# State-space scan in a Mamba and mixture-of-experts kernel: half of the product with B written in place over the spread B row

### What does this kernel compute?

```python
def mamba_block(seq, in_proj_w, conv_w, conv_b, x_proj_w, dt_proj_w, dt_proj_b, A_log, D, out_proj_w):
    ...
    dt = jax.nn.softplus(jnp.einsum('blr,dr->bld', dt, dt_proj_w) + dt_proj_b)
    A = -jnp.exp(A_log)
    def step(h, inputs):
        dt_t, B_t, C_t, u_t = inputs
        dA = jnp.exp(dt_t[:, :, None] * A)
        h = dA * h + (dt_t * u_t)[:, :, None] * B_t[:, None, :]
        y = jnp.einsum('bdn,bn->bd', h, C_t)
        return (h, y)
    ...
    y = ys.transpose(1, 0, 2) + u * D
    y = y * jax.nn.silu(z)
    return jnp.einsum('bld,ed->ble', y, out_proj_w)
...
x = x + _L0_conv_ref(_ln_c(x), ...)          # the Mamba block: 256 inner channels, 16 states
t = _to_tokens(x)
t = t + _L0_ffn_ref(_ln_t(t), ...)           # 8 experts, top 2, and one shared expert
```

### What was edited?

The product is made in two instructions of 384 columns instead of one of 768. The first half goes to one PSUM bank of its own; the second half is written over the bank that holds the spread row, once the first half has been made from it, and is scanned from there. The halves have semaphores of their own (m_dBu0 and m_dBu, m_h0 and m_h). The first product waits for the first scan of the step before, not the second; a wait stands between the two products; the first scan waits for the first product alone. TensorE's step now opens on m_h, the second scan of the step, where it opened on m_dBu, the product: the row's bank is no longer free when the product is made. One bank is left unused.

```diff
-        Yt, Dt = pair[0], pair[2]
+        Yt, D0 = pair[0], bank[4]
...
-        m_dBu, m_h = sem("m_dBu"), sem("m_h_scanned")
+        m_dBu0, m_dBu = sem("m_dBu_half0"), sem("m_dBu")
+        m_h0, m_h = sem("m_h_half0_scanned"), sem("m_h_scanned")
...
-                        after(v, m_h, i)
-                        nv.tensor_tensor(Dt[:, :, 0:T], dtu[k][:, :, :],
-                                         Bb[n % 2][:, 0:T].unsqueeze(1).to_broadcast([P, HALF, T]),
-                                         ALU.mult).then_inc(m_dBu, 1)
+                        after(v, m_h0, i)
+                        Bn = Bb[n % 2][:, 0:T]
+                        dBu = (D0[:, 0:T], Bn)
+                        nv.tensor_tensor(dBu[0], dtu[k][:, 0, :], Bn, ALU.mult).then_inc(m_dBu0, 1)
+                        v.wait_ge(m_dBu0, i + 1)
+                        nv.tensor_tensor(dBu[1], dtu[k][:, 1, :], Bn, ALU.mult).then_inc(m_dBu, 1)
 
                         if behind and n == 3:
                             gate_y(g - 1, (j - 1) % 3)
                         if front and n == 5:
                             residue(g + 1, 1 - k)
-                        v.wait_ge(m_dBu, i + 1)
                         v.wait_ge(m_dA, i + 1)
                         after(v, m_hC, i - HRING + 1)
                         after(v, m_carry, NPAIR * g + (n - HRING) // 2 + 1)
                         for h in range(HALF):
                             init = (h0 if j == 0 else carry)[:, n, h:h + 1]
+                            v.wait_ge((m_dBu0, m_dBu)[h], i + 1)
                             scan = nv.tensor_tensor_scan(hs[:, m, h, :], dA[(NS * j + n) % AHEAD][:, h, :],
-                                                         Dt[:, h, 0:T], init, ALU.mult, ALU.add)
-                        scan.then_inc(m_h, 1)
+                                                         dBu[h], init, ALU.mult, ALU.add)
+                            scan.then_inc((m_h0, m_h)[h], 1)
...
-                        pe.wait_ge(m_dBu, NS * g + n + 1)
+                        pe.wait_ge(m_h, NS * g + n + 1)
```

### What did one profiled run look like?

One profiled execution on the slowest core, in us unless ns is written; L12 is line 12 of the kernel. 1 busy time (PEld: TensorE's weight loads), 2 busy tenths in 40 slices (PEclk: granted clock), 3 DMA queues, 4 the chain that ended last, 5 costly groups with the idle time before them and its releaser, 6 DMA issues.

```text
span 2694.5 us, 27944 instructions
## 1 busy us (share of the span) xinstructions
PE 2387.7 (89%) x7648; PEld 1241.2 (46%) x7649; DVE 1353.2 (50%) x1632; ACT 1025.1 (38%) x2041; POOL 1235.5 (46%) x1086
## 2 busy tenths in 40 slices
PE   5688888888888888886999999999999999999995
PEld 3344444444444444443444444444444444444443
DVE  1899999999999999998131111111111111111112
ACT  3777776776776776773211011111111111111110
POOL 2789888888888889887006000011111111111110
PEclk7999999999999999999999999999999999999997
DMA  4122222222222222222100300313131331331116
GB/s 167 50 63 68 72 69 63 71 69 63 72 69 63 71 69 63 77 69 70 40 24 25 117 23 27 113 23 117 23 117 23 117 117 27 113 117 23 27 24 148
DMA packets 69262, 186.04 MB, mean 69 GB/s; under 512 B 10080, under 2 KB 15304, under 8 KB 66336
## 3 DMA queue, kind: packets, MB, share of 16 engines
q1 hardware_dynamic: 57424, 160.06, 18.3%
q0 software_dynamic: 11728, 24.73, 4.8%
HBM read 158.14 MB, written 26.62 MB: 69 GB/s over the span
## 4 chain that ended last, share of the span: by engine, by line
PE 49%; DVE 31%; issue 10%; DMA 4%; ACT 3%; POOL 2%; DVEq 1%; SPq 0%; POOLq 0%; ACTq 0%
PE pair L1495 28%; DVE WALL L1060 19%; PE single L1507 16%; DVE pair L1046 10%; DMA u<-xrows,gix 2%; PE pair L1477 1%; PE pair L1518 1%; DMA WALL<-yrows 1%; PE single L1518 1%; PE pair L1371 1%; DMA u<-xrows 1%; PE single L1276 1%; ACT WALL L818 1%; DVEq L275 1%; PE pair L1271 1%
## 5 line engine op out<-in xcount | busy, mean ns | idle before, releaser
L1495 PE MATMUL pair<-WALL,z 128*128 (+1 forms) x1952 | 850.3, 593 | 3.0 <-ACT z L880 3.0
L565 POOL TENSOR_TENSOR WALL<-WALL 128x768 f32<-128x768 f32 x384 | 694.4, 1815 | 149.4 <-DVE WALL L1060 101.0
L1060 DVE TENSOR_TENSOR_SCAN WALL<-WALL,carry,pair 128x384 f32<-128x384 f32 x640 | 613.5, 1001 | 21.2 <-DVE pair L1046 6.0
L1495 PEld LDWEIGHTS pair<-WALL,z 128*128 128x128 f32 x1952 | 366.9, 190 | 442.8 <-issue 441.2
L1371 PE MATMUL pair<-WALL,ident 128*128 128x384 f32 x1536 | 555.2, 486 | 1.5 <-DVE pair L1046 1.5
L818 ACT ACTIVATE WALL<-dt,An 128x384 f32<-128x384 f32 x768 | 421.9, 606 | 137.0 <-POOL dt L465 70.5
L1046 DVE TENSOR_TENSOR pair<-dtu,pair 128x768 f32<-128x768 f32 x384 | 368.9, 961 | 53.8 <-POOL dtu L469 16.1
L886 ACT ACTIVATE dt<-pair 128x512 f32<-128x512 f32 x122 | 72.9, 597 | 814.2 <-PE pair L1495 814.2
L1371 PEld LDWEIGHTS pair<-WALL,ident 128*128 128x128 f32 x1536 | 284.5, 191 | 138.0 <-issue 19.1
L1187 DVE SCALAR_TENSOR_TENSOR dtu<-dt,tab,pair 128x512 f32<-128x512 f32 x86 | 64.3, 748 | 549.0 <-ACT dt L886 549.0
L1364 PE MATMUL pair<-S,sel 96*128 96x384 bf16 x384 | 128.0, 334 | 177.1 <-DVE pair L1046 173.8
(11 more groups left out here) (227 smaller groups left out, 2229.3 us busy)
## 6 DMA issues: line engine op xcount, KB each, us to landing
WALL<-crows SPq DMA_DIRECT2D x192, 384.0 KB, 3.5
WALL<-in_L_ffn_w_dram SPq DMA_DIRECT2D x24, 2048.0 KB, 13.8
X<-in_x_dram SPq DMA_DIRECT2D x4, 1152.0 KB, 6.5
xrows<-rows SPq DMA_DIRECT2D x24, 192.0 KB, 3.5
u<-xrows SPq DMA_DIRECT2D x18, 256.0 KB, 2.8
WALL<-yrows SPq DMA_DIRECT2D x4, 1152.0 KB, 16.1
out_dram<-X SPq DMA_DIRECT2D x8, 576.0 KB, 11.1
WALL<-in_L_ffn_sw_dram SPq DMA_DIRECT2D x2, 2048.0 KB, 17.1
```

What stands on the lines that cost most here:

```text
L565: pool.tensor_tensor(hC[m], hs[:, (NS * j + n) % HRING, :, :], Cs[G % 3][:, n % CG, :].unsqueeze(1).to_broadcast([P, HALF, T]), ALU.mult). ...
L1060: scan = nv.tensor_tensor_scan(hs[:, m, h, :], dA[(NS * j + n) % AHEAD][:, h, :], Dt[:, h, 0:T], init, ALU.mult, ALU.add)
L1495: last = mm(bank[2 * w + q][:, :], xT[k][:, r, :], WALL[:, ds(off + (w * RR * I + r * I + q * 512), 512)], start=(r == 0), stop=(r == RR - 1))
```

### How long did it take before?

| | |
|---|---|
| median of three runs | 2693.16 us (2692.11 to 2694.31) |
| profiled execution, its own time | 2696.24 us |
| its span, mean granted TensorE clock | 2694.5 us, 0.981 |
| 600 to 1100 us: PE, DVE, ACT, POOL busy | 413.02, 470.81, 358.58, 435.66 us |
| 1400 to 2694 us: PE, DVE busy | 1255.80, 177.87 us |
| DVE product, start to start, four steps from 802.48 us | 3.11, 3.02, 3.11, 3.02 us |
| PE `spread` waits for the product, 600 to 1100 us | 67.5 us in 67 waits, longest 1.5 us |
| POOL product with C waits for PE `add_y`, 600 to 1100 us | 19.9 us in 10 waits, longest 2.0 us |

### What happened to the run time?

The edit cost 0.56% of the run time.

| | before | after |
|---|---|---|
| median of five runs each | 2694.31 us (2692.11 to 2696.95) | 2709.2 us (2708.98 to 2711.74) |
| ratio to before, 95% interval | | 1.0056 (1.0042 to 1.0071) |
| span of the profiled execution | 2694.5 us | 2707.5 us |
| scan stage, first product to last | 1194.9 us | 1206.8 us |

The account below looks back on a forecast made before the run. The prediction took VectorE to bound the scan stage, busy 470.81 of 500 us. A gain of 2.7 us a chunk less waits of 1.9 left 0.8, 18 us in all: 2675 us, between 2635 and 2718.

Parts of the forecast that it names:

- waits of 1.9 us a chunk: Scan stage: the gating at step 3 late by 1.4 us a chunk, plus about 0.5 for GpSimd's dt·u.
- The gain: Scan stage: dividing the product saves 0.17 us a step, 2.7 a chunk, 65 us in 24 chunks.
- The step time: VectorE's scan step: falls from about 3.06 us to 2.89 with the product in two parts.
- its five terms: VectorE's step, two product parts and two scans with one wait left: 0.54 + 0.04 + 0.46 + 0.92 + 0.92 = 2.89 us.
- The gating's wait: Step 3: TensorE's adding, before 1.1 us ahead of the gating, comes 0.8 to 1.8 late; 1.4 us a chunk taken.
- The wait of the first product: GpSimd's dt·u, before 2.8 us ahead of its reader on VectorE, may come late, by about 0.5 us a chunk.
- two roads: Ways to delay GpSimd's dt·u: dt's product on TensorE and the freeing of the ring of four, both 2 us later.
- The other road: GpSimd's ring of four is freed 2 us later; GpSimd already waits 2.0 us at step 4.
- The rival: Late TensorE holds nearly full GpSimd at step 4, both waits grow to 2 us: about 2720 us; slower: 0.25.
- The harmless part: TensorE's step opens about 1.9 us later, but the row for step n+2 has a whole step to arrive.

### Why was the prediction wrong?

The prediction forecast 2675 us (2635 to 2718) and a faster kernel; the kernel took 2709.2, which is 0.56% slower. It set a gain of 65 us from the divided product against waits of 1.9 us a chunk, 46 in 24 chunks. The runs show a gain of 47 against waits of 61. Both terms were mis-sized, each to the side of a faster kernel: the gain was read too large, one wait was put at about half of what it measured, and a third wait, at step 5, stood in no term.

**The main cause.** TensorE's step opens behind both scans instead of behind the product, about 1.9 us later, and VectorE then waits for what that step makes. With TensorE's step opened at the product again, and only the writers of the row's bank held back, the otherwise unchanged kernel took 2648.6 us and had none of these waits. The kernel before with nothing but the late opening took 2727.7 us instead of 2693.5. The waits of VectorE in the changed kernel, over the whole span (us in total, times, longest), are those of a chunk's first product for dt·u from GpSimd, of the gating of y at step 3 for TensorE's adding, and of the residue of B at step 5 for ScalarE's copy of TensorE's projections:

```profile
DVE pair L1049 <- POOL dtu L470: 38.5, 23, 17.8
DVE yd L1014 <- PE pair L1374: 28.8, 23, 1.5
...
DVE Rm L1007 <- ACT dtr L694: 19.4, 18, 7.8
```

Less the kernel's first wait of each kind (17.8 and 7.8, which the kernel before has too) that is 20.7, 28.8 and 11.6 us, together 61; the changed kernel and the one with the early step are 60.6 us apart. The gain of the divided product is what is left when the waits are taken away: the scan stage of the kernel whose TensorE opens early took 1148.1 us, that of the kernel before 1194.9, so 47. The balance, 14 us slower, is near the 11.9 by which the stage grew and the 14.9 of the medians.

**The step time was right.** A product in two parts and two scans, issued with one wait among them, was to take 2.89 us (its five terms add up to 2.88); it took 2.87, in starts 0.57, 0.47, 0.92 and 0.91 us apart.

**The gain was over-read.** It was taken as 0.17 us a step from a step of 3.06 and multiplied by all 384 steps: 65 us, where 47 were there. The 3.06 came from four steps in the middle of the kernel. From gating to gating the chunks before took 50.43 us in the middle, but 49.3 in the first and last images, where the scans start 0.04 us behind the product at every step and not 0.12 at every other one. The first and last images are written out and the middle runs in a loop with its wait counts in registers; that this makes the difference was argued and not tried. With the divided product and the early step most of the difference is gone: its chunks take 47.5 to 47.8 us in the outer images and, but for one of 51.7, 47.9 to 48.3 in the middle. So dividing gave 1.7 us a chunk in the outer images and 2.3 in the middle, where 2.7 were forecast for every one; 11 of the 18 us too many lie in the outer images.

In the traces a VectorE operation that waits for nothing recent starts about 0.09 us ahead of the end of the one before it, and one that waits for it 0.03 behind: operations of 542 ns start 0.45 us apart without such a wait and 0.57 apart with one. The Trainium skill, VectorE: DVE Perf Modes, section The DRAIN you can't avoid, says that the next operation does not start until the pipeline is empty, and that one which is not held starts earlier; the traces show such earlier starts. The same section says that eight copies took the same time with a semaphore behind each as with one behind the last, so that the semaphore costs nothing extra there. Here the wait cost 0.12 us a step, and the measurement decides.

**The gating's wait was sized right.** The prediction took 1.4 us a chunk for it; it was 28.8 over 23, so 1.25.

**The wait of the first product was mis-sized.** It was put at 0.5 us a chunk and was 20.7 over 22, so 0.94. Of the two roads that were named for it, the late product for dt on TensorE is the one that the trace shows. In the chunk read, that product starts 17.74 us behind the gating where it was 15.05 before, and GpSimd's dt·u 38.11 behind it where it was 35.46: the delay is whole at TensorE and grows no further. ScalarE waits for that product, and GpSimd for ScalarE:

```profile
810.89 0.91 PE L1321 MATMUL single<-dtr,Wd 8*128 8x384 f32 x2
...
811.90 0.58 ACT L704 ACTIVATE absx<-single,db 128x384 f32<-128x384 f32 x1 [1.46 <-PE single L1321]
...
819.52 1.82 POOL L460 TENSOR_TENSOR dt<-absx,onex 128x768 f32<-128x768 f32 x1 [0.88 <-ACT absx L714]
...
831.26 1.80 POOL L470 TENSOR_TENSOR dtu<-dt,u 128x768 f32<-128x768 f32 x1
```

The other road, GpSimd held at step 4 until its ring of four comes free, is in the trace too (up to 4.6 us where it was 2.0), but in this chunk GpSimd has made it good by the time of dt, where it stands idle again.

**The wait at step 5 was missed.** It was in no term: 11.6 us. At step 5 VectorE takes the residue of B from what ScalarE copies after TensorE's projections of step 3. Before, that had slack. The late step took the slack, and the clock took the rest: as the gating holds back the scans, TensorE is idle for 2.88 us ahead of step 3, the granted clock falls to 0.50, and the projections take 2.77 instead of 1.46 us. With three matmuls of constants put into that gap the clock stayed at 1.00, the projections took 1.46 us, this wait shrank to 1.4 us in total and the kernel took 2697.1 us. So keeping the clock up in that gap gave back 12 of the 15 us. The Trainium skill, TensorE: Matmul & The Clock Gate, section What's actually happening, says that the throttled state is the default and activity releases it; the trace agrees, with the clock at 0.50 behind 0.12 us of matmuls in 3 us.

**The rival came nearer in time than in cause.** As the way to a slower kernel the prediction gave GpSimd held at step 4 by the late TensorE until both waits grow to 2 us a chunk, and 2720 us. The time came out three quarters of the way from the forecast to that figure, but the two waits stayed at 1.25 and 0.94, and the hold did not carry the second. That the time lies near it is partly luck: the smaller gain and the wait at step 5 made it up.

**The harmless part was harmless.** No product of VectorE in the changed kernel waits for the spread row, though it is spread two microseconds later.

**What stays open.** With the gating moved one step later the kernel took 2675.9 us; there the wait at step 5 stayed at 10.1 us though the clock had not fallen. ScalarE had waited for the projections 23 times in the changed kernel and, past its first chunk, never here, so its own order of work holds the copies back; no kernel with that order changed was run. Why the scans start later in the middle images, and the chunk of 59.0 us in the kernel with six extra matmuls, are not explained.

### What carries over to other kernels?

When a buffer's release moves behind an engine's next work, look at what else hangs on that event: here one wait stood for "the row's bank is free" and also for "TensorE may start its step", and only the first had to move. Split such a wait before you pay for it, and place it directly ahead of the instruction that writes the buffer. Before a bank is saved by writing in place, time the version that spends it: the product divided into two banks of its own, with TensorE's step opened early, took 2606 us, 103 less than the changed kernel and 42 less than in place with an early step.

Multiply a gain per step only by steps that were looked at: compare the first, the middle and the last chunk. And a sum of waits should list every consumer of the delayed engine, with its slack before; the one left out here had a slack that was never read.

### What did the runs show of the hardware?

- Two VectorE operations of 542 ns on 384 columns start 0.45 us apart when the second waits for nothing recent, and 0.57 apart when it waits for the first. Over 384 steps that is an estimate of 46 us; the two fastest kernels here, which differ in it, are 42 us apart, and the faster has 10 us of other waits on VectorE that the slower has not.
- An idle stretch of 2.88 us on TensorE was followed by a granted clock of 0.50 over 3 us, and 2.10 us of matmuls that nobody reads, put into that stretch, kept it at 1.00 and made the kernel faster by 12 us.
- A float32 matmul of 384 columns shows as two records, started 0.32 us apart, so six of them took 4.03 us and three 2.10; who counts a record as a matmul halves its cost.
